# A bound on the row index of the scatters of a two-layer graph network

## The edit

Both places that scatter pass a bound to the indirect transfer: the largest valid index, 49,999, with the flag that an index above it is no error. Rows with a larger index are left out by the transfer. The indices are worked out as before, and the spare rows stay in the table.

```diff
@@ edge_pass_relational (E1, E2): scatter
                     pool.indirect_dma_start(
                         s, bass.IndirectOffsetOnAxis(ap=c["scat"][:, k:k + 1], axis=0),
-                        summed[:, g % 2, t * D:(t + 1) * D], None, compute_op=ALU.add).then_inc(added, 16)
+                        summed[:, g % 2, t * D:(t + 1) * D], None,
+                        bounds_check=NODES - 1, oob_is_err=False, compute_op=ALU.add).then_inc(added, 16)
```

## What the kernel has to compute

```python
h = relu(layernorm(x))
# twice, with weights w1/sl1/b1 and then w2/sl2/b2
msg = (h @ W[type])[src]                       # one of 8 matrices for each edge
h = relu(segment_sum(msg, dst, 50000) + h @ SW + b)
x = x + h
h = relu(layernorm(x))
e = layernorm(relu(relu(concat(h[src], h[dst], edge_attr) @ eW1 + eb1) @ eW2 + eb2), eg, ebeta)
u = relu(concat(h, segment_sum(e, dst, 50000)) @ nW1 + nb1) @ nW2 + nb2
out = x + layernorm(h + u, ng, nbeta)
```

## Where the time went without the edit

| what | value |
| --- | --- |
| median of three runs | 2960.8 us (2960.65 to 2963.27) |
| profiled execution, its own time | 2965.21 us |
| its span | 2963.5 us |
| busy: PE, DVE, ACT, POOL | 2203.0, 2125.7, 1585.1, 2016.0 us |
| granted TensorE clock, mean | 0.923 |
| software queue (gathers and scatters) | 109760 packets, 90.00 MB, 20.0% of 16 engines |
| scatters issued in E1 and E2, in E3 | 392, 196 |
| first and last scatter of E1 and E2 | starts at 258.7 and 1537.2 us |
| first and last scatter of E3 | starts at 1882.3 and 2542.0 us |

### Its profile

How to read it: one execution, slowest core, us unless ns; L and a number is a source line. 1 busy time by engine, 2 the same in 40 slices (tenths; PEclk the granted TensorE clock), 3 DMA queues, 4 the chain that set the end, 5 groups by cost and what they waited for, 6 DMA issues and landing times. The chain is left out here.

```text
span 2963.5 us, 56389 instructions
## 1 busy us (share of the span) xinstructions
PE 2203.0 (74%) x16219; PEld 1880.8 (63%) x16219; DVE 2125.7 (72%) x7344; ACT 1585.1 (53%) x3382; POOL 2016.0 (68%) x1479
## 2 busy tenths in 40 slices
PE   4778988888578898888835665677777777566765
PEld 4678988888578898888835554444444444454553
DVE  6878877777333677666628775677777777499999
ACT  5996655555333444444417766444444443467774
POOL 6754777655667288888767773688877776455555
PEclk9999999999889999999978888899998988799998
DMA  7985555555389545555439998345444443466663
GB/s 245 313 287 132 108 103 101 99 86 95 39 319 365 177 86 86 87 87 86 77 66 400 412 409 324 84 85 94 84 91 84 84 91 50 144 192 191 197 197 131
DMA packets 268196, 473.22 MB, mean 160 GB/s; under 512 B 62736, under 2 KB 142288, under 8 KB 268112
## 3 DMA queue, kind: packets, MB, share of 16 engines
q1 hardware_dynamic: 158352, 382.24, 39.4%
q0 software_dynamic: 109760, 90.00, 20.0%
HBM read 291.28 MB, written 180.81 MB: 159 GB/s over the span
## 5 line engine op out<-in xcount | busy, mean ns | idle before, releaser
L1135 POOL DMA_INDIRECT s<-E_summed,c_scat x392 | 654.2, 1669 | 285.8 <-ACT E_summed L1314 164.9
L1363 PE MATMUL ps<-c_w,E_masked 128*128 128x128 f32 x6272 | 722.1, 276 | 3.2 <-DVE E_masked L1166 3.2
L1363 PEld LDWEIGHTS ps<-c_w,E_masked 128*128 128x128 f32 x6272 | 713.6, 193 | 4.0 <-DVE E_masked L1166 4.0
L1166 DVE SCALAR_TENSOR_TENSOR E_masked<-E_type_row,E_hT 128x512 f32<-128x512 int32 x784 | 484.6, 688 | 79.4 <-ACT E_hT L1283 66.9
L366 POOL DMA_INDIRECT E_src_rows<-s,c_src x392 | 414.9, 1058 | 166.5 <-issue 118.0
L1473 POOL DMA_INDIRECT s<-E_summed,c_scat x196 | 320.9, 1637 | 107.9 <-issue 56.4
L366 POOL DMA_INDIRECT E_src_rows<-in_x,c_src x196 | 192.9, 984 | 103.5 <-issue 74.2
L1462 POOL DMA_INDIRECT E_ends<-x,c_near x196 | 198.2, 1011 | 95.7 <-issue 57.3
L1314 ACT COPY E_summed<-ps 128x512 f32<-128x512 f32 x98 | 57.5, 586 | 374.9 <-DMA s<-E_summed,c_scat 374.9
L572 PE MATMUL ps<-c_sl,N_hT 128*128 128x128 f32 x1568 | 199.9, 282 | 18.1 <-DVE N_out L407 13.0
L1378 PE MATMUL ps<-E_msg,E_same 128*128 128x128 bf16 (+1 forms) x2450 | 207.3, 241 | 1.3 <-DVE E_msg L1216 1.3
(11 more groups left out here) (142 smaller groups left out, 4787.5 us busy)
## 6 DMA issues: line engine op xcount, KB each, us to landing
s<-N_out SPq DMA_DIRECT2D x147, 512.0 KB, 4.9
N_xin<-in_x SPq DMA_DIRECT2D x98, 512.0 KB, 13.1
N_sin<-s SPq DMA_DIRECT2D x98, 512.0 KB, 5.6
E_dst_row<-in_dst_line SPq DMA_DIRECT2D x147, 256.0 KB, 4.8
E_type_row<-in_type SPq DMA_DIRECT2D x98, 256.0 KB, 3.9
N_xin<-s SPq DMA_DIRECT2D x49, 512.0 KB, 6.1
x<-N_x SPq DMA_DIRECT2D x49, 512.0 KB, 11.3
N_xin<-x SPq DMA_DIRECT2D x49, 512.0 KB, 4.0
```

What stands on the lines that cost most here:

```text
L1135: pool.indirect_dma_start(s, bass.IndirectOffsetOnAxis(ap=c["scat"][:, k:k + 1], axis=0), summed[:, g % 2, t * D:(t + 1) * D], None, compu ...
L1166: nc.vector.scalar_tensor_tensor(out=masked[:, u % 2, r, :], in0=type_row[:, u, :], scalar=float(r), in1=hT[:, u % 2, :], op0=ALU.is_equal ...
L1363: ins = nc.tensor.matmul(ps[:, 2 + u % 2, t * D:(t + 1) * D], masked[:, u % 2, r, t * P:(t + 1) * P], w[:, r, :], start=(r == 0 and t == 0 ...
```

## Timing with the edit

Run time went down by 0.96%.

The changed kernel takes 2931.8 us (2928.4 to 2934.5, four runs) against 2960.7 us before, a ratio of 0.9904 (0.9891 to 0.9916): 28.9 us faster, where 34 us slower was predicted. The profiled execution took 2928.41 us, with a span of 2926.7 us.

The account below looks back on a forecast made before the run. The prediction took scatters to pace all three edge passes: landing in E1, GpSimd's issue length in E2 and E3. With 25 us saved and 59 us added, the sum was 34 us more, about 2995 us, range 2880 to 3110 us.

Parts of the forecast that it names:

- E1 hangs on the landing of a group's scatters: In edge pass E1, four issues of about 1.86 us, a landing of 3.7 us and a restart follow one another, 11.5 us a group.
- E2 and E3 are held by the length of GpSimd's issues: In edge passes E2 and E3, GpSimd's issues and gaps fill the stretch (584 of 600 us in E3), whatever the DMA engines do.
- Three rows in ten are merged duplicates or padding: In the scatters, some three rows in ten were estimated to be merged duplicates, whose descriptors the change takes away.
- Leaving them out shortens the landing by 0.5 us, 25 us in E1: In E1, fewer descriptors shorten the landing by 0.5 of 3.7 us in 49 groups, 25 us saved.
- The compare costs 0.1 us an issue, 59 us in all: At all 588 scatter issues, comparing 128 indices adds 0.1 us each on the pacing chains, 59 us added.
- The rival: GpSimd writes no descriptors for rows left out, issues shorten by perhaps 0.15 us, total near 2860 us; chance of faster 0.36.

## Review

### Why the prediction was wrong

The kernel is 28.9 us faster (0.9904), and the main cause is not what the change is about. With the bound a register move stands ahead of each of the 588 scatters. With such moves and no bound on 585 of the 588 scatters the kernel took 0.9938 (0.9924 to 0.9951) of its time before; with a bound that leaves nothing out, 0.9939 (0.9926 to 0.9953); and with the full change, on the same chip as that bound, 0.9925 (0.9911 to 0.9939). Of the 20.9 us gained there, 15.3 us are there with nothing left out and 5.6 us are put down to the rows left out; the intervals of these two overlap. What the same rows left out would give without moves was not run, so the two shares need not simply add up.

- **E1 hangs on the landing of a group's scatters: right.** From the first to the last scatter E1 fell from 548.4 to 531.1 us with the bound that excludes nothing and to 528.8 us with the full change, while an issue kept its length. The landing, from the end of a group's last issue to ScalarE's next copy, went from 3.14 to 2.54 and 2.34 us.
- **E2 and E3 are held by the length of GpSimd's issues: right for E3, nearly for E2.** With nearly every row left out E3 still took 655.8 us, while E2 took 504.6 us; on the same chip a bound that leaves nothing out had 656.4 and 516.6 us. With the full change E2 fell by 4 us on the same chip.
- **Three rows in ten are merged duplicates or padding: right,** 22,803 of 75,264. That the change takes their descriptors away was not so: the queue has 109760 packets as before, and each row left out keeps one, of 8 bytes.
- **Leaving them out shortens the landing by 0.5 us, 25 us in E1: wrong in size.** Against the bound that excludes nothing they shorten the landing by 0.2 us (2.54 to 2.34 us) and give 2.3 us in E1 and 3.9 us in E2, of 5.6 us in all. The kernel with nearly all 75,264 rows left out, which has no moves, took 35.2 us less than the kernel before on its chip; 22,803 rows would be 10.7 us of that in proportion. Both are far under 25 us. The 3.7 us that the forecast started from were those of one group; the mean of groups 20 to 39 was 3.3 us. With hardly a row to add, the landing in E1 was still 2.50 us, and in E2 of the same kernel 1.18 us, so most of it is not the rows' own data. The packet records point to the type and index rows and the stored source rows that SyncE moves on the same DMA engines just then. In the kernel before, the scatters of a group come in two bursts, with the third's and fourth's only some 8 to 10.5 us after the first issue, and less than one of their packets a group between 5.5 and 7.5 us, while the row transfers run from 4.9 to 9.8 us. In every kernel that adds rows the last scatter packet ends 0.8 to 0.9 us after the row transfers: 10.6 after 9.8 us in the kernel before, 9.6 after 8.8 us in the kernel with the full change. No run moved or removed the row transfers, so that they hold the landing is argued from these times. The Trainium skill, "DMA: Bandwidth & Descriptors", section "Queues, rings and completion order", says that a DMA engine takes turns between the queues that have work, packet by packet. The trace fits that from 8 to 9.8 us, where packets of both are served; between 5.5 and 7.5 us it shows row transfers almost alone, although the third issue ended at 5.7 us, and why the scatter's packets wait there is open.
- **The compare costs 0.1 us an issue, 59 us in all: this step failed, and it turned the sign.** Nothing of that size was there. Issues took 1662 and 1636 ns after, for 1669 and 1637 ns before; on one chip with a bound that excludes nothing 1671 and 1639 ns, for 1660 and 1631 ns, some 6 us over all 588 at most. With moves and no bound an issue took 1672 and 1642 ns, so not even these few ns belong to a compare. The difference between a scatter and a gather (1669 and 1058 ns) was no price for a compare, and no row of the trace before showed one. Without the 59 us the sum would have been 25 us saved, near the 28.9 us measured; that would have been luck, since most of the gain came from elsewhere.
- **The rival, that GpSimd writes fewer descriptors and its issues become shorter: not so.** With nearly all rows left out an issue took 1664 and 1627 ns, and the packets were 109760 as before. (The rival's sum gave E1 25 us from the issues, where 196 of them at 0.15 us make 29 us.)
- **Not foreseen at all: the move.** With it the row transfers' packets in E1 take 97 to 104 ns instead of 123 to 127 ns (queue share over packets), without a change in their number or bytes in a group, and the row transfers of a group end some 0.7 us earlier after its first issue.

Open is why. The compiler puts the wait for `summed` on the move instead of on the transfer, and the moves make GpSimd's program longer, which can shift where code or data lie. Neither was tried by itself. Nor are the moves the only way to shorter row transfers. A kernel without moves, with every row added but tables of another size, had 100 ns a packet in E1 too, row transfers that end at 9.2 us and an E1 of 539.6 us, which would fit a matter of layout. The kernel with the bound at row 0, without moves and with 8-byte packets in place of the rows, had 115 ns. The split was measured where the change gained 20.9 us, not where it gained 28.9 us.

### What to carry to other kernels

Before a gain is credited to what a change leaves out, run the change with its mechanism on and its effect off: here a bound above every index kept three quarters of the gain. Count the instructions of every variant, not only of the two kernels: 588 more of them were the first sign, a control whose count had not moved had lost its moves to the compiler, and a bound of 0 left out the rows but had no moves either, so it can't be set beside the variants that have them. Where a pass is paced by the landing of small transfers, look first at the large ones that other queues put on the same engines in those microseconds: by their times they, more than the number of small rows, went with the landing here.

### What the runs showed of the hardware

- A row that the bound excludes still has its packet: 8 bytes, 17 ns beside 88 ns for a row that is added (8 ns where nearly all are excluded), and the time in which GpSimd writes the transfer does not change (1.67, 1.66 and 1.66 us with 0%, 30% and nearly 100% of the rows left out).
- The same row transfers, equal in number and bytes in a group, took 123 to 127 ns a packet in E1 in three traces without register moves on GpSimd's queue and 97 to 104 ns in six with them. Without moves it was also 100 ns with larger tables and 115 ns with nearly all rows left out, so the moves are one thing that changes it and not the only one.
- With a move ahead of it the transfer itself no longer carries the wait, and the next scatter of E1 started 0.9 to 1.0 us after ScalarE's copy began, where it was 0.8 us in the kernel before.
- The kernel before took 2960.7, 2954.1, 2955.1 and 2959.1 us on the four occasions, so a difference of 0.2% between two of these occasions is no result.
